# Head mixing as block-diagonal TensorE products, with the output projection in the same phase

### Which function is being tuned?

```python
B, S, E = x.shape
H, D = (N_HEADS, HEAD_DIM)
q = (x @ Wq.T + bq).reshape(B, S, H, D)
k = (x @ Wk.T + bk).reshape(B, S, H, D)
v = (x @ Wv.T + bv).reshape(B, S, H, D)
cos, sin = _rope_tables(S, D)
q = _apply_rope(q, cos, sin)
k = _apply_rope(k, cos, sin)
qk = jnp.einsum('bshd,bstd->bsht', q, k) / jnp.sqrt(jnp.float32(D))
att = jax.nn.softmax(qk, axis=-1)
out = jnp.einsum('bsht,bstd->bshd', att, v)
out = jnp.swapaxes(out, 1, 2).reshape(B, S, E)
return out @ Wo.T + bo
...
x = _layernorm(x + _L3_attn_ref(x, L3_attn_Wq, L3_attn_bq, L3_attn_Wk, L3_attn_bk, L3_attn_Wv, L3_attn_bv, L3_attn_Wo, L3_attn_bo), axis=-1)
```

### What was edited?

A pair of tiles (256 tokens) is 32 groups of eight tokens. Rotated Q and K and plain V are stored to DRAM by rows and read back with the head dimension (for V: the head) on the partitions: eight loads each, 16 partitions by 32 groups by 16 elements, in pieces of 16 floats. K and V land on the diagonal blocks of zeroed 128x128 matrices, one for each group; so one product of a group's Q (128x32) with its K matrix gives the 16x16 scores of eight tokens. Four groups stand side by side in the four 32-row column groups of TensorE, which puts the scores of a tile in 128x512. The softmax runs on that shape, divides before the value product, and the probabilities are transposed, multiplied with the V matrices, transposed back and written straight into the operand of the output projection, which now stands in the same phase with its residual sum and layer norm. K and Q loads are issued by SyncE, V loads by GpSimd. The bias of the projection is one product of 33 rows in the split form. The weights of the output projection are loaded a phase earlier.

The diff, with declarations, other removed lines and unchanged parts cut:

```diff
-    def __init__(self, phase, last=False, y_scale=None, whole=None):
+    def __init__(self, phase, last=False, y_scale=None, whole=None, bufs=2):
...
-        self.y = phase.ps("y", [P, 2, 512])
-        self.tx = phase.ps("tx", [P, 2, 512]) if not last else None
+        self.bufs = bufs
+        self.y = phase.ps("y", [P, bufs, 512])
+        self.tx = phase.ps("tx", [P, bufs, 512]) if not last else None
...
-        need(e, self.xt_hi, t - 1)
+        need(e, self.xt_hi, t + 1 - self.bufs)
...
-def head_mixing_phase(core, tag, O, next_raw, next_bias):
+def head_mixing_phase(core, tag, next_raw):
...
+    H, HD, A = 16, 16, 8
+    NG, NH = 32, NT // 2
+    n_w = KD * 3 * D
+    qk_rows = nc.dram_tensor("l3_qk", [NT * P, 2 * D], F32).ap()
+    v_rows = nc.dram_tensor("l3_v", [NT * P, D], F32).ap()
     with Phase(core, tag) as ph:
...
+        act_wo, dve_wo, wo_ready, n_wo = split_on(ph, wo[0], wo[1], KD * D, at=n_w, name="wo")
+        at = n_w + KD * D
+        bias = core.raw[0:33, at:at + 3 * D]
+        at += 3 * D
+        RT = core.raw[:, at:at + 4 * D].rearrange("p (f c) -> p f c", f=2)
+        at += 4 * D
+        E = core.raw[:, at:at + 4 * D].rearrange("p (n c) -> p n c", n=2)
+        bias2 = ph.sb("bias2", [33, 3 * D], F32R)
+        ones = ph.sb("ones", [33, P], F32R)
         trig = ph.sb("trig", [P, 2, TPB, 8])
...
         RO = ph.sb("RO", [P, 2, 2 * D])
...
+        VV = ph.sb("VV", [P, 2, D])
+        Qc = ph.sb("Qc", [P, 2, NG, 32])
+        KB = ph.sb("KB", [P, 2, NG, P])
+        VB = ph.sb("VB", [P, 2, NG, P])
+        PT = ph.sb("PT", [P, 2, 512])
+        OT = [ph.sb("OT_hi", [P, 2, KD, S], F32R), ph.sb("OT_lo", [P, 2, KD, S], F32R)]
+        mx = ph.sb("mx", [P, 2, 32])
+        sm = ph.sb("sm", [P, 2, 32])
+        rc = ph.sb("rc", [P, 2, 32])
         qk_ps = ph.ps("qk", [P, 2, 512])
...
+        v_ps = ph.ps("v", [P, 1, 512])
+        SC = ph.ps("SC", [P, 2, 512])
+        W = ph.ps("W", [P, 512])
+        tail = Tail(ph, bufs=1)
...
+        src_qk = qk_rows.rearrange("(n c a) (x d t) -> n x a d c t", c=NG, a=A, x=2, d=HD)
+        src_v = v_rows.rearrange("(n c a) (t d) -> n a t c d", c=NG, a=A, t=H)
+
+        def spread(x):
+
+            return x.rearrange("p (q k h) -> p k h q", q=8, k=2, h=32)[:, :, 0:H, :]
+
+        def placed(x, t):
+
+            b, j = divmod(t, TPB)
+            return x[:, b % 2].rearrange("p k (h r) -> p k h r", r=32)[:, :, :, 8 * j:8 * j + 8]
 
         with nc.Block() as block:
             @block.sync
             def _(e):
...
                 e.dma_start(trig[:], core.arrays["trig"].rearrange("f (t p) c -> p f t c", p=P)).then_inc(const_in, 16)
+                e.wait_ge(bias_set, 1)
+                for row in (0, 32):
+                    e.dma_start(bias[row:row + 1, :], core.arrays["l3_bqkv"]).then_inc(bias_in, 16)
                 e.wait_ge(w_ready, n_split)
+                e.wait_ge(wo_ready, n_wo)
                 core.load_raw(e, next_raw)
...
+                for n in range(NH):
+                    for t in (2 * n, 2 * n + 1):
+                        e.wait_ge(ro_done, t + 1)
+                        e.dma_start(qk_rows[t * P:(t + 1) * P, :], RO[:, t % 2]).then_inc(qk_out[t % 2], 16)
+                        e.wait_ge(v_done, t + 1)
+                        e.dma_start(v_rows[t * P:(t + 1) * P, :], VV[:, t % 2]).then_inc(v_out[t % 2], 16)
+                    if n < 2:
+                        e.wait_ge(blank, 2 * n + 2)
+                    need(e, sc_ready, 2 * n - 2)
+                    for i in range(2):
+                        e.wait_ge(qk_out[i], 16 * (n + 1))
+                    for a in range(A):
+                        e.dma_start(KB[16 * a:16 * a + 16, n % 2, :, 16 * a:16 * a + 16], src_qk[n, 1, a]).then_inc(k_in[n % 2], 16)
+                        e.dma_start(Qc[16 * a:16 * a + 16, n % 2, :, 0:H], src_qk[n, 0, a]).then_inc(q_in[n % 2], 16)
+
+            @block.gpsimd
+            def _(e):
+                e.memset(bias, 0.0).then_inc(bias_set, 1)
+                for i in range(2):
+                    e.memset(KB[:, i], 0.0).then_inc(blank, 1)
+                    e.memset(Qc[:, i], 0.0).then_inc(blank, 1)
+                e.memset(VB[:], 0.0).then_inc(blank, 1)
+                e.memset(tail.half[:], -0.5).then_inc(tail.pow_c, 1)
+                e.wait_ge(tail.pow_c, 1)
+                e.wait_ge(blank, 5)
+                for i in range(NH + 6):
+                    if i == 1:
+                        e.wait_ge(core.bias_loaded, bias_n)
+                        e.tensor_tensor(core.X[:], core.X[:], core.bias[:].unsqueeze(1).broadcast_to([P, NT, D]),
+                                        ALU.add).then_inc(bias_done, 1)
+                    if i < NH:
+                        need(e, pv_ready, 2 * i - 2)
+                        for j in range(2):
+                            e.wait_ge(v_out[j], 16 * (i + 1))
+                        for a in range(A):
+                            e.dma_start(VB[16 * a:16 * a + 16, i % 2, :, 16 * a:16 * a + 16], src_v[i, a]).then_inc(v_in[i % 2], 16)
+                    for n in (2 * (i - 4), 2 * (i - 4) + 1):
+                        if 0 <= n < NT:
+                            tail.pool_rstd(n)
+                        if 0 <= n - 2 < NT:
+                            tail.pool_xt(n - 2)
+                e.wait_ge(tail.xt_lo, NT)
 
             @block.tensor
             def _(e):
...
+                def project(t):
                     for ps, lo, hi, free, ready in ((qk_ps, 0, 2 * D, rt_done, qk_ready),
...
+                                                    (v_ps, 2 * D, 3 * D, v_done, v_ready)):
+                        nb = ps.shape[1]
+                        need(e, free, t + 1 - nb)
+                        out = ps[:, t % nb, 0:hi - lo]
+                        e.matmul(out, ones[:], bias2[:, lo:hi], start=True, stop=False)
                         for k in range(KD):
                             for j, (xi, wi) in enumerate(HI_LO):
                                 mm = e.matmul(out, core.XT[xi][:, k, t * P:(t + 1) * P], wv[wi][:, k, lo:hi],
                                               start=False, stop=(k == KD - 1 and j == 2))
                         mm.then_inc(ready, 1)
 
...
+                def scores(t):
+                    n = t // 2
+                    if t % 2 == 0:
+                        e.wait_ge(k_in[n % 2], 16 * A * (n // 2 + 1))
+                        e.wait_ge(q_in[n % 2], 16 * A * (n // 2 + 1))
+                    need(e, ot_lo, t - 1)
+                    for s in range(4):
+                        for g in range(4):
+                            c = 16 * (t % 2) + 4 * s + g
+                            mm = e.matmul(SC[32 * g:32 * g + 32, t % 2, P * s:P * s + P], Qc[:, n % 2, c, :], KB[:, n % 2, c, :],
+                                          start=True, stop=True, tile_position=(0, 32 * g))
+                    mm.then_inc(sc_ready, 1)
+
+                def turn(t):
+                    e.wait_ge(p_done, t + 1)
+                    for s in range(4):
+                        mm = e.transpose(SC[:, t % 2, P * s:P * s + P], E[:, t % 2, P * s:P * s + P], core.ident[:])
+                    mm.then_inc(tp_ready, 1)
+
+                def values(t):
+                    n = t // 2
+                    if t % 2 == 0:
+                        e.wait_ge(v_in[n % 2], 16 * A * (n // 2 + 1))
+                    e.wait_ge(pt_done, t + 1)
+                    need(e, os_done, t)
+                    for s in range(4):
+                        for g in range(4):
+                            c = 16 * (t % 2) + 4 * s + g
+                            col = P * s + 32 * g
+                            mm = e.matmul(W[32 * g:32 * g + 32, P * s:P * s + P], PT[:, t % 2, col:col + 32], VB[:, n % 2, c, :],
+                                          start=True, stop=True, tile_position=(0, 32 * g))
+                    mm.then_inc(pv_ready, 1)
+
+                def turn_back(t):
+                    e.wait_ge(os_done, t + 1)
+                    for s in range(4):
+                        mm = e.transpose(SC[:, t % 2, P * s:P * s + P], E[:, t % 2, P * s:P * s + P], core.ident[:])
+                    mm.then_inc(ot_ready, 1)
+
+                def output(n):
+                    b, j = divmod(n, TPB)
+                    if n == 0:
+                        e.wait_ge(wo_ready, n_wo)
+                    e.wait_ge(ot_lo, TPB * (b + 1))
+                    need(e, tail.summed, n)
+                    for k in range(KD):
+                        for m, (oi, wi) in enumerate(HI_LO):
+                            mm = e.matmul(tail.y[:, 0, 0:D], OT[oi][:, b % 2, k, j * P:(j + 1) * P], wov[wi][:, k, :],
+                                          start=(k == 0 and m == 0), stop=(k == KD - 1 and m == 2))
+                    mm.then_inc(tail.y_ready, 1)
+
+                e.wait_ge(w_ready, n_split)
+                e.wait_ge(ones_set, 1)
+                e.wait_ge(bias_lo, 1)
```

(229 more changed lines are left out.)

33 lines of the change are left out of this document (removed).

### Where does the old version spend its time?

One profiled execution on the slowest core, in us unless ns is written; L12 is line 12 of the kernel. 1 busy time (PEld: TensorE's weight loads), 2 busy tenths in 40 slices (PEclk: granted clock), 3 DMA queues, 4 the chain that ended last, 5 costly groups with the idle time before them and its releaser, 6 DMA issues. The chain is left out here.

```text
span 2062.5 us, 27967 instructions
## 1 busy us (share of the span) xinstructions
PE 1769.2 (86%) x9270; PEld 1155.1 (56%) x9270; DVE 1496.7 (73%) x2508; ACT 894.9 (43%) x1972; POOL 404.4 (20%) x652
## 2 busy tenths in 40 slices
PE   6999999958978899999945788987987888737998
PEld 5344444347857765666634434436775665537786
DVE  4999999866656636755536689976444999976766
ACT  2578778854423322333312367764333223114221
POOL 2110000040301237522225220004141000024011
PEclk9799999988989989999976899998997898776999
DMA  6221111010000193321131352211000011111000
GB/s 204 62 74 35 39 35 36 16 62 19 1 9 1 60 369 65 68 68 63 52 102 54 81 135 61 57 30 61 1 1 6 6 21 18 18 23 60 8 16 19
DMA packets 102328, 109.18 MB, mean 53 GB/s; under 512 B 55001, under 2 KB 76521, under 8 KB 100266
## 3 DMA queue, kind: packets, MB, share of 16 engines
q1 hardware_dynamic: 92138, 85.84, 14.3%
q0 software_dynamic: 10048, 21.54, 3.5%
HBM read 70.24 MB, written 37.10 MB: 52 GB/s over the span
## 5 line engine op out<-in xcount | busy, mean ns | idle before, releaser
L627 DVE TENSOR_REDUCE l_MX_s<-l0a_SM 128x2 f32<-128x1024 f32 x256 | 303.9, 1221 | 20.1 <-PE l0a_SM L616 19.6
L693 ACT ACTIVATE l0a_PT<-l0a_ST 128x512 f32<-128x512 f32 x512 | 271.5, 602 | 91.7 <-PE l0a_ST L685 91.5
L1802 PE MATMUL l3a_sc<-l3a_PRD_s,ident 128*128 128x256 f32 x512 | 141.0, 444 | 40.4 <-DVE l3a_PRD_s L1856 40.4
L627 DVE TENSOR_REDUCE l2x_MX_s<-l2a_SM 128x2 f32<-128x1024 f32 x128 | 150.7, 1220 | 24.4 <-PE l2a_SM L616 24.3
L693 ACT ACTIVATE l2a_PT<-l2a_ST 128x512 f32<-128x512 f32 x256 | 137.7, 599 | 60.8 <-PE l2a_ST L685 60.0
L1802 PEld LDWEIGHTS l3a_sc<-l3a_PRD_s,ident 128*128 128x128 f32 x512 | 114.6, 227 | 63.8 <-DVE l3a_PRD_s L1856 43.8
L685 PE MATMUL l0a_ST<-l_QA_s,l_KA_s 50*128 50x512 f32 x512 | 146.1, 433 | 0.6 <-ACT l0a_PT L693 0.6
L706 PE MATMUL l0a_PV<-l0a_PT,l_VA_s 128*32 128x512 f32 x1024 | 137.9, 610 | 3.0 <-ACT l0a_PT L693 0.4
L1423 PE MATMUL l1e_UG<-l1e_wall_s,l1e_XTb_s 128*128 x312 | 140.4, 592 | 0.0
L616 PE MATMUL l0a_SM<-l_KA_s,l_QA_s 48*128 48x512 f32 x512 | 135.6, 492 | 5.3 <-DVE l_MX_s L627 4.5
L1516 DVE TENSOR_TENSOR l1e_H_s<-l1e_SU_s,l1e_UG 128x512 f32<-128x512 f32 x55 | 37.8, 687 | 121.6 <-PE l1e_UG L1423 121.6
(11 more groups left out here) (487 smaller groups left out, 4413.7 us busy)
## 6 DMA issues: line engine op xcount, KB each, us to landing
l1e_wall_s<-l_w SPq DMA_DIRECT2D x8, 1536.0 KB, 20.3
l_QA_s<-l_Qs SPq DMA_DIRECT2D x64, 96.0 KB, 2.3
l_KA_s<-l_Ks SPq DMA_DIRECT2D x128, 48.0 KB
l2x_QA_s<-l_Qs SPq DMA_DIRECT2D x192, 32.0 KB, 1.8
l_gathered<-l1e_zero_s SPq DMA_DIRECT2D x1, 4992.0 KB, 17.2
l1e_Xg_s<-l_gathered SPq DMA_DIRECT2D x39, 128.0 KB, 2.1
l1c_G_s<-l_results SPq DMA_DIRECT2D x16, 256.0 KB, 6.0
l2x_KA_s<-l_Ks SPq DMA_DIRECT2D x64, 64.0 KB, 1.9
```

Source lines behind the costliest of these rows:

```text
L627: e.tensor_reduce(to, SM[:, number["max", u, i] % 2], AXX, ALU.max).then_inc(mx_done, 1)
L693: e.activation(PT[:, (u * NS + s) % 4, a, :], ST[:, n % 3, :], ACT.Exp).then_inc(exp_done, 1)
L1802: mm = e.matmul(sc_ps[:, t % 2, 0:H * H], core.ident[:], PRD[:, t % 2, d, :], start=(d == 0), stop=(d == HD - 1))
```

### How long did it take before?

| what | value |
|---|---|
| time, median of 3 runs | 2066.29 us (2064.6 to 2069.68) |
| profiled execution, its own time | 2063.72 us |
| its span in the trace | 2062.5 us |
| TensorE busy | 1769.2 us (86%) |
| VectorE busy | 1496.7 us (73%) |
| ScalarE busy | 894.9 us (43%) |
| GpSimd busy | 404.4 us (20%) |
| VectorE busy from 1720 to 1760 us (head mixing) | 39.52 of 40 us |
| granted TensorE clock there | 0.83 of full speed |
| VectorE busy from 1820 to 1840 us (change to the output phase) | 11.70 of 20 us |

### What was predicted before the run?

Bound by a chain across pairs of tiles, not throughput: start 20, filling 18, six pairs 144, GpSimd 32, two pairs without projection 30, drain 20, first wait 4 make 268 us, 59 us less; kernel 2007 us, range 1955 to 2050.

### What happened to the run time?

The edit saved 3.6% of the run time.

The kernel takes 1990.4 us (median of 4 runs, 1988.1 to 1995.3) instead of 2066.2 us: ratio 0.9635, 95% interval 0.962 to 0.965, 75.8 us less.

What follows compares the result with a forecast made beforehand.

Steps and rivals of the forecast that it cites:

- VectorE's passes go, and a chain takes their place: Head mixing: some 211 us of VectorE passes and the separate output phase go; a chain binds instead of throughput.
- the list of the chain's links: Per pair, one after another: scores, shift, exponent, rotation, division, transpose, copy, values, gather, second rotation, transpose back, split.
- A pair takes 24 us: Head mixing: the chain of one pair of tiles was estimated at 24 us, six pairs at 144 us.
- GpSimd's variance step behind the V loads adds 8 us to four pairs: Variance step behind eight V loads: 3.0 us landing and eight issues at 0.54 us or more, 4 x 8 = 32 us.
- The ends of the phase: Head mixing's beginning and end: start 20 us, two filling iterations 18, first wait for data 4, drained output 20.
- Start, filling and the first wait for data: Beginning of the head mixing phase: start 20 us, two filling iterations 18 us, first wait for data 4 us.
- the drained output: End of the head mixing phase: output work left after the last pairs, put at 20 us.
- the two pairs without projection: Head mixing: two pairs of tiles that run without projection, put at 30 us together.
- the six other pairs, GpSimd's share included: Head mixing: six pairs at 24 us, 144 us, plus GpSimd's 4 x 8 = 32 us.
- The strongest way to the other side: Gathers in 64-byte pieces slow or stall GpSimd's queue: pairs over 40 us, phase about 350, kernel 2090; slower 0.08.

### Why was the prediction right?

The forecast was 59 us less, 2007 us; measured were 75.8 us less, 1990.4 us. The main cause of the gain: VectorE no longer paces the head mixing. The mixing alone, with the output work left out, takes 202.4 us where the old kernel took 285.65 us (from 1545.19 us to 1830.84 us), 83.3 us less. The merged output takes back part of that: 53.1 us against 41.4 us as a phase of its own, 11.7 us more. Together that is the 71.6 us by which the phase fell.

- *VectorE's passes go, and a chain takes their place.* Right in the main; the list of the chain's links was off. VectorE's busy time fell from 1496.7 to 1314.5 us, 182 us, but the phase by 71.6 us only, since each pair of tiles now waits for the split of the pair before: TensorE stood idle 59.5 us ahead of the scores for that reason. More than half of this was GpSimd's late variance step (third point); with that step moved ahead, 26.0 us were left. No engine is busy over four fifths of a pair. Lengthening one link shows the chain as well: with the small products of scores and values run column group after column group, 2.43 us instead of 1.08 us for a tile's values, seven of the eight pairs grew by 2.8 to 5.9 us. The forecast's list of links had the division and the transpose back in it and no projection. ScalarE's timeline in a pair shows otherwise:

```profile
1666.60 3.38 ACT L1955 ACTIVATE raw<-l3a_qk,l3a_trig_s 128x64 f32<-128x64 f32 x16 [1.48 <-PE l3a_qk L1858]
...
1676.78 0.60 ACT L1972 ACTIVATE raw<-l3a_W 128x512 f32<-128x512 f32 x1 [3.66 <-PE l3a_W L1891]
```

The first rotation waits 1.48 us for the pair's first projection, and the gather of the second tile waits 3.66 us for values that TensorE computes behind the second projection. Before ScalarE's copies of the transposed tiles no idle time stands in this pair, so the division and the transposes were done when it came to them.

- *A pair takes 24 us.* Right as a number: the two pairs with a projection but without output took 24.4 and 23.4 us; with the variance step moved ahead, the pairs with output took 21.7 us once and 23.9 us three times. The 24 us were not added up from the links, so that they fit says little of the links; and they hold for the clock that TensorE had here: with the output work left out, pairs with the same work took 22.0 us at a granted clock of 0.81 and 24.0 us at 0.71.
- *GpSimd's variance step behind the V loads adds 8 us to four pairs.* Right, and shown by itself: those pairs took 30.4 to 32.4 us, VectorE waiting 7.9 to 8.0 us in each; with the variance step ahead of the loads and nothing else changed, the kernel took 1960.9 us and the phase 222.4 instead of 255.5 us. The parts differ from those of the forecast, and the misses cancel: in the pair looked at, VectorE waited 2.0 us until the V store had landed (forecast 3.0), 5.07 us for eight issues (eight times 0.54 or more) and 0.9 us for the variance step itself. So the merging of the output projection gave nothing as it was written: the output work in this phase cost 53.1 us where it had cost 41.4 us, and costs 20.0 us once the order on GpSimd is mended.
- *The ends of the phase.* These terms were mis-sized, and the misses cancel in part. Start, filling and the first wait for data were put at 42 us and took 35.6 us; the drained output at 20 us and took 12.9 us; the two pairs without projection at 30 us and took 18.1 + 17.0 = 35.1 us; the six other pairs, GpSimd's share included, at 176 us and took 171.8 us. The sum was 268 us, the phase took 255.5 us. At the start two misses of opposite sign stand together. From the first instruction to VectorE's first rotation it took 13.2 us instead of 20 us: the split of the projection weights took VectorE 1.83 us and not 9.34 us as in the old kernel, since GpSimd's sum of X and its bias no longer ran beside it (lines in the last section), and TensorE's first product came 6.1 us into the phase instead of 10.5 us. From the fourth rotation to the first scores it took 8.3 us instead of 4 us.
- *The strongest way to the other side, gathers in 64-byte pieces that stall.* It didn't come: eight V loads were issued in 5.07 us, a K or Q load in a median of 0.5 us on SyncE, all landed in about 5 us, and a pair's loads are used only a whole pair later; TensorE waited for them 10.9 us, at the first pair.

Before the small products were run column group after column group, their price in that order was put too high: 0.22 us each was expected from the old kernel's 256-column products, 2.43 / 16 = 0.15 us was measured, and the phase grew by 29.5 us and not by 55 to 80 us. What stays open is how much of the 23.9 us of a pair could be overlapped, by putting the second rotation behind the split for example; that wasn't tried. Nor was it tried what two parts of the change are worth by themselves: the output weights loaded a phase earlier, and the bias as one product of 33 rows, which took TensorE's bias products from 19.8 + 11.9 = 31.7 us to 10.2 + 7.3 = 17.5 us.

### What carries over to other kernels?

When the busiest engine of a stage is relieved, price the new stage by its chain, not by busy times: list for each step what it waits for, across iterations, and look for the one semaphore that closes the loop. An engine that issues transfers and also does small steps that others wait for should do the small steps first: here eight loads ahead of a 0.8 us variance step cost 33 us of the phase. A merged phase pays only where its work really runs beside the other; measure the host phase with the guest left out.

### What did the runs show of the hardware?

Side by side, four column groups did sixteen products of 32 output rows in 1.08 us, in turn in 2.43 us, 2.25 times as long, both at a granted clock of 1.00. The Trainium skill, "TensorEngine Tiling (Array Packing)", section Theoretical Speedup, gives up to 4 times for a dimension of 32 or less; the run is below it. The records of the products in turn still overlap, 32 of at least 0.27 us each in 2.43 us, so the ratio is not one against products one by one.

The scores that open a pair ran wholly or in part at a lowered clock, but for those of the last pair. Timeline of TensorE, the 64 score records of a pair after a short and after a long idle time:

```profile
1628.87 2.78 PE L1871 MATMUL l3a_SC<-l3a_KB_s,l3a_Qc_s 128*32 128x128 f32 x64 [3.83 <-DVE l3a_OT_lo_s L2042]
...
1659.34 3.64 PE L1871 MATMUL l3a_SC<-l3a_KB_s,l3a_Qc_s 128*32 128x128 f32 x64 [12.74 <-DVE l3a_OT_lo_s L2042]
```

And the granted clock in the second of them, at the beginning and at the end of the first, and in the values of a tile in mid-pair (columns as in the table by stretch):

```profile
1659.40:1662.90 3.50, 3.50 (x64) 3.12 (x64) 1.51 (x3) 0.12 (x1) 0.00 (x0) 0.50 1.79 63
1628.90:1629.60 0.70, 0.70 (x28) 0.70 (x32) 0.16 (x1) 0.00 (x0) 0.00 (x0) 1.00 0.53 196
1630.90:1631.60 0.70, 0.70 (x17) 0.32 (x8) 0.60 (x1) 0.07 (x1) 0.00 (x0) 0.50 0.03 3
1671.40:1672.40 1.00, 1.00 (x33) 0.80 (x33) 0.65 (x3) 0.37 (x1) 0.00 (x0) 1.00 0.76 280
```

After 12.74 us of idling the whole stretch ran at 0.50, the lower level of 1.2 GHz, and took 3.64 us. After 3.83 us of idling it began at the upper level of 2.4 GHz and fell to the lower one on the way, and took 2.78 us; the values in mid-pair ran at 2.4 GHz, 1.08 us a tile. A short idle time does not secure the upper level: with GpSimd's variance step moved ahead of its V loads, scores after 4.74 us of idling also ran at 0.50 throughout and took 3.64 us. What the clock costs is read from two successive pairs of the run that left the output work out:

```profile
1629.50:1651.50 22.00, 16.49 (x180) 12.32 (x176) 8.23 (x16) 11.17 (x42) 4.97 (x8) 0.81 0.72 73
1651.50:1675.50 24.00, 18.77 (x181) 13.69 (x177) 8.23 (x16) 11.18 (x42) 4.97 (x8) 0.71 0.74 66
```

VectorE, ScalarE and GpSimd were busy for the same time in both. TensorE was busy 2.3 us longer at the lower granted clock, and the pair took 2.0 us longer.

One rotation on VectorE took 9.52 us instead of 0.43 us while GpSimd added the bias to X:

```profile
1573.00 9.52 DVE L2017 TENSOR_TENSOR l3a_RO_s<-raw 128x256 f32<-128x256 f32 x1 [3.51 <-ACT raw L1955]
```

```profile
1573.41 8.82 POOL L1832 TENSOR_TENSOR X<-X,bias 128x4096 f32<-128x4096 f32 x1
```

The Trainium skill, "SBUF — State Buffer", section "SBUF: two separate sides", describes a port pair that VectorE and GpSimd hold one at a time, for a whole instruction, where VectorE has two SBUF inputs and GpSimd reads SBUF; the trace agrees, with the rotation ending 0.3 us after the sum on GpSimd. By the records the rotation had begun 0.41 us ahead of the sum and was held all the same. Here it fell into the wait for the first gathered data, which TensorE had until 1581.26 us.

In the old kernel the same sum had stood beside VectorE's split of the projection weights at the start of the phase. The lines are GpSimd's and VectorE's before, and VectorE's after:

```profile
1545.13 8.81 POOL L1833 TENSOR_TENSOR X<-X,bias 128x4096 f32<-128x4096 f32 x1 [0.49 <-POOLq L939]
```

```profile
1546.29 9.34 DVE L144 TENSOR_TENSOR l3a_w_lo_s<-raw,l3a_w_hi_s 128x1024 fp32r<-128x1024 f32 x2 [0.93 <-ACT l3a_w_hi_s L136]
```

```profile
1546.77 1.83 DVE L144 TENSOR_TENSOR l3a_w_lo_s<-raw,l3a_w_hi_s 128x1024 fp32r<-128x1024 f32 x2 [0.92 <-ACT l3a_w_hi_s L136]
```

With the sum put off by an iteration the split took 1.83 us instead of 9.34 us.
